# Expert stage of a GPS graph layer: a software pipeline over groups, and its second layer as three fp32r products

## The chip, the cores and the metric

The kernel runs on one core of a Trainium2 chip, as one program. The metric is the device time of one execution in microseconds (us): the median over the runs, beside one execution under the hardware profiler, whose trace all rows come from. Engines are written as in the profile: PE is TensorE's matmul, PEld its weight load, DVE is VectorE, ACT is ScalarE, POOL is GpSimd, SP is the engine that only issues DMAs here.

## The reference, cut to what matters

One layer of a graph network over 6250 nodes with 256 features: a message-passing branch and an attention branch, whose sum is `x2`, and then a mixture-of-experts block. The router picks two of eight experts once, from the mean over all nodes. So every node goes through the same two experts, and the block is, for a layer-normalised input `z`:

```python
h   = gelu(z @ W1[e] + b1[e])          # 256 -> 512, for each of the two experts e
out = sum(w[e] * (h @ W2[e] + b2[e]))  # 512 -> 256, weighted by the router
y   = layernorm(z' + out) * gamma + beta
result = x2 + y                        # z' is the normalised x2
```

The sums are asked for in fp32. Only the last part of the kernel, from the router on, matters here.

## The kernel before, in words

The phases before (normalisation, keys and values, attention, message passing with indirect DMAs of edges) and the router (`route_phase`) are left as they are. `route_phase` loads the two chosen experts, splits the first layer's weights `e1` into a high part (rounded to fp32r) and a low part (the rest), and scales the second layer's weights `e2` by the router's weights.

`moe_phase` then works through the nodes in groups of 500 (`GN`), each of four subtiles of 125 rows; twelve groups are full and the thirteenth has two subtiles (250 rows). `zT`, the transposed input, is in SBUF whole. For a group:

- ACT copies the group's slice of `zT` to the high part of `z_s` (L1948) and DVE subtracts it for the low part (L1978). This is issued in the group before.
- PE makes the hidden layer in eight tiles of 128 features (`TILES`): for each tile six fp32r matmuls with 500 moving columns (two halves of the contraction by the three products high-high, high-low, low-high of `PARTS`), into one of the four banks of `psF` (L2046).
- ACT applies gelu from `psF` into `hg` in fp32 (L1957).
- PE, two tiles behind (`BEHIND`), takes each gelu tile into the second layer: for each of the four subtiles one fp32 matmul, which the chip runs as two instructions with a weight load each, 256 columns, summed in `psN` over the eight tiles (L2057).
- DVE works by rows: it normalises `x2` into `y` (L1994, once the group's `x2` has been loaded), adds the second bias (L1998), makes the next group's `z_s` low part, adds `psN` (L2004), and does the last layer norm: statistics (L2007, L2011), a reciprocal square root by Newton steps (L122 to L132), scaling (L2016), gamma, beta and `x2` (L2020 to L2022).
- SP loads `x2` (L1929) when the former group's `y` is done, and stores `y` (L1932); then it waits for the store to land and raises `y_stored`:

```python
                sp.wait_ge(y_out, g * 16 + 16)
                sp.sem_inc(y_stored, 1)
```

There is one buffer each of `x2`, `y`, `hg` and `z_s`. Each engine has its own queue, written out by hand; they wait for each other by semaphores, and the group loop is a loop on each engine. POOL has no work in this stage.

Of the kernel before, what the change touches and what calls it, by code (L numbers as in the profile page):

```python
# [30 lines left out]
F32 = mybir.dt.float32  # L31
F32R = mybir.dt.float32r
# [111 lines left out]
def gps_layer(nc, io):  # L144

    with ExitStack() as whole:
# [69 lines left out]
        moe_phase(nc, io, sb, psum, sem, beat, accT, z_mv, e1, e2, e1b, zb2, x2_dram)  # L216
# [1671 lines left out]
def moe_phase(nc, io, sb, psum, sem, beat, zT, z_mv, e1, e2, e1b, zb2, x2_dram):  # L1888
# [5 lines left out]
    BEHIND = 2  # L1894
    with ExitStack() as ctx:
        gb = sb(ctx, "gb", [P, 2, D])
        z_s = sb(ctx, "z_split", [P, 2, K2, GN], F32R)
        hg = sb(ctx, "hg", [P, TILES, GN])
        x2 = sb(ctx, "x2m", [SUB, GS, D])
        y = sb(ctx, "ym", [SUB, GS, D])  # L1900
# [6 lines left out]
        psN = psum(ctx, "psN4", [P, GS, 512])  # L1907
        gb_in = sem(ctx, "gb_in")
        x2_in = sem(ctx, "x2_in")
        y_out = sem(ctx, "y_out")  # L1910
        y_stored = sem(ctx, "y_stored")
# [3 lines left out]
        f_saved = sem(ctx, "mf_saved")  # L1915
        n_ready = sem(ctx, "mn_ready")
# [211 lines left out]
```

## Time and profile before

| | |
|---|---|
| median of 3 runs | 2188.91 us (2184.91 to 2190.66) |
| the profiled execution: its time | 2193.41 us |
| the profiled execution: its span | 2191.6 us, mean granted TensorE clock 0.949 |
| expert stage (from the first DMA of `moe_phase` to the end) | 1792.66 to 2191.6 us, 398.9 us |

The span runs from the first to the last instruction on the core, and the execution's own time has 1.8 us more around it. Times inside the trace are given from the span's start.

### The profile page before, as it was taken

The numbers are of one execution on the slowest core, as the hardware profiler recorded it, in microseconds if no ns is written. First come the engines' busy times: TensorE is split into PE (matmuls) and PEld (weight loads), VectorE is DVE, ScalarE is ACT, GpSimd is POOL, SyncE is SP. The second block draws the span as 40 slices with busy tenths as digits, with TensorE's granted clock in tenths as the row PEclk, the third lists the DMA queues.
The fourth block names the chain that finished last, engine by engine and source line by source line (L and its number), as shares of the span: only waits on it lengthen the run. The fifth ranks groups of instructions, "written<-read, shape, count | busy, mean of one in ns | idle before, by whom it ended". The sixth has DMA issues, their size and how long they took to land. (4 is left out here: it accounts for less than half of the span.)

```text
span 2191.6 us, 33214 instructions
## 1 busy us (share of the span) xinstructions
PE 1763.2 (80%) x10036; PEld 1345.5 (61%) x10036; DVE 1126.3 (51%) x3044; ACT 556.7 (25%) x1043; POOL 894.8 (41%) x955
## 2 busy tenths in 40 slices
PE   1123888877989999899738999999999949899885
PEld 0012666644665566655626888888888837777774
DVE  5241333336766777667543555555555534445554
ACT  1121222222333323343111222222222222222221
POOL 3123777765777767777627433333330000000000
PEclk9999999997999999999968999999999969999998
DMA  3334555542433334433353333333331110111001
GB/s 99 119 118 163 148 151 151 147 122 81 117 116 110 113 107 126 117 108 107 105 171 104 111 93 107 103 103 94 90 90 53 51 63 19 37 37 33 31 30 38
DMA packets 128157, 212.69 MB, mean 97 GB/s; under 512 B 16079, under 2 KB 98419, under 8 KB 127859
## 3 DMA queue, kind: packets, MB, share of 16 engines
q0 software_dynamic: 39936, 109.11, 17.8%
q1 hardware_dynamic: 88179, 103.08, 14.3%
q8 instruction: 20, 0.33, 0.1%
q14 instruction: 22, 0.18, 0.0%
HBM read 166.89 MB, written 45.23 MB: 97 GB/s over the span
## 5 line engine op out<-in xcount | busy, mean ns | idle before, releaser
L860 POOL DMA_INDIRECT ring<-table_dram,stage x416 | 417.7, 1004 | 177.9 <-issue 115.9
L1741 PE MATMUL psF<-h_split,w_ih 128*128 128x500 f32 (+1 forms) x1872 | 426.8, 386 | 3.1 <-DVE h_split L1580 3.1
L1741 PEld LDWEIGHTS psF<-h_split,w_ih 128*128 128x128 f32 x1872 | 343.2, 190 | 68.2 <-DVE h_split L1580 3.5
L1502 POOL DMA_INDIRECT gnn_ring<-table_dram,gnn_stage x208 | 209.4, 1007 | 295.9 <-PE gnn_psG L1702 240.1
L533 POOL DMA_INDIRECT kv_ring<-table_dram,kv_stage x208 | 202.9, 975 | 69.9 <-issue 60.4
L2046 PE MATMUL psF<-z_split,e 128*128 128x500 f32 (+1 forms) x624 | 180.7, 437 | 56.3 <-DVE z_split L1978 56.3
L1183 PE MATMUL psF<-x1T,w 128*128 128x500 f32 (+1 forms) x416 | 195.1, 599 | 9.1 <-ACT x1T L927 8.7
L1195 PE MATMUL psN<-w,ffh 128*125 128x256 f32 x800 | 180.2, 384 | 17.3 <-DVE ya L1039 17.3
L2057 PE MATMUL psN<-e,hg 128*125 128x256 f32 x800 | 185.3, 379 | 0.0
L2046 PEld LDWEIGHTS psF<-z_split,e 128*128 128x128 f32 x624 | 128.1, 211 | 85.3 <-issue 57.7
L1195 PEld LDWEIGHTS psN<-w,ffh 128*125 128x125 f32 x800 | 149.2, 189 | 39.9 <-issue 18.3
L2057 PEld LDWEIGHTS psN<-e,hg 128*125 128x125 f32 x800 | 149.3, 187 | 24.0
L443 PE MATMUL psT<-ident,xnb 125*128 125x125 f32 x100 | 29.4, 435 | 149.2 <-DVE xnb L411 149.2
L1183 PEld LDWEIGHTS psF<-x1T,w 128*128 128x128 f32 x416 | 78.1, 196 | 85.8 <-issue 84.2
L1628 DVE TENSOR_TENSOR gi<-gi,gg 128x500 f32<-128x500 f32 (+1 forms) x52 | 34.3, 660 | 164.6 <-ACT gg L1477 164.6
L443 PEld LDWEIGHTS psT<-ident,xnb 125*128 125x128 f32 x100 | 15.8, 207 | 162.4 <-issue 143.0
L677 PE MATMUL psKV<-wkv,xT 128*125 128x512 f32 x200 | 100.5, 627 | 18.3 <-DVE vx L595 18.3
L1957 ACT ACTIVATE hg<-psF,e1b 128x500 f32<-128x500 f32 (+1 forms) x104 | 68.1, 661 | 178.4 <-PE psF L2046 178.1
L1477 ACT ACTIVATE gi<-psF,gnn_cols 128x500 f32<-128x500 f32 (+1 forms) x52 | 34.5, 663 | 285.8 <-PE psF L1741 285.8
L1712 PE MATMUL psF<-acc_split,w_rel 128*128 128x500 f32 x312 | 78.0, 408 | 35.3 <-DVE acc_split L1564 35.3
L1994 DVE TENSOR_SCALAR ym<-x2m,z_mv 125x256 f32<-125x256 f32 x50 | 17.3, 408 | 170.2 <-DMA x2m<-x_dram 170.2
L937 ACT ACTIVATE ffh<-psF,colb 128x500 f32<-128x500 f32 (+1 forms) x104 | 68.5, 661 | 118.5 <-PE psF L1183 116.9
(193 smaller groups left out, 2622.4 us busy)
## 6 DMA issues: line engine op xcount, KB each, us to landing
root_dram<-root SPq DMA_DIRECT2D x50, 250.0 KB, 2.8
root_tile<-root_dram SPq DMA_DIRECT2D x12, 1000.0 KB, 5.4
ring<-table_dram,stage POOLq DMA_INDIRECT x416
xin<-in_x SPq DMA_DIRECT2D x10, 625.0 KB
xn_dram<-xnb SPq DMA_DIRECT2D x10, 625.0 KB
table_dram<-xhl SPq DMA_DIRECT2D x10, 625.0 KB
xng<-xn_dram SPq DMA_DIRECT2D x12, 500.0 KB
s_dram<-yb SPq DMA_DIRECT2D x12, 500.0 KB
```

The costliest lines, as they stand in the source:

```text
L533: pool.indirect_dma_start(out=ring[:, h, c, :], out_offset=None, in_=io["table_dram"][:, :], in_offset=bass.IndirectOffsetOnAxis(ap=stage[ ...
L677: last = nc.tensor.matmul(psKV[0:SUB, j % 2, :], xT[:, j % 2, k, :], wkv[:, k, :], start=(k == 0), stop=(k == K2 - 1))
L860: pool.indirect_dma_start(out=ring[:, r, c, :], out_offset=None, in_=io["table_dram"][:, :], in_offset=bass.IndirectOffsetOnAxis(ap=stage[ ...
L937: nc.scalar.activation(ffh[:, s, 0:n], psF[:, bank, 0:n], ACT.Relu, bias=colb[:, B1 + s:B1 + s + 1]).then_inc(f_saved, 1)
L1183: last = nc.tensor.matmul(psF[:, bank, 0:n], w1[:, k, s * P:(s + 1) * P], x1T[:, k, 0:n], start=(k == 0), stop=(k == K2 - 1))
L1195: last = nc.tensor.matmul(psN[0:SUB, p, s % 2, :], ffh[:, k, s * SUB:(s + 1) * SUB], w2[:, k, :], start=(k == 0), stop=(k == FF // P - 1))
L1502: pool.indirect_dma_start(out=ring[:, r, c, :], out_offset=None, in_=io["table_dram"][:, :], in_offset=bass.IndirectOffsetOnAxis(ap=stage[ ...
L1712: last = nc.tensor.matmul(psF[:, m % F, 0:GN], w_rel[:, wp, k, m * P:(m + 1) * P], acc_s[:, xp, k, :], start=(k == 0 and (wp, xp) == PARTS ...
L1741: last = nc.tensor.matmul(psF[:, pos % F, 0:n], w_ih[:, wp, k, x * DH + m * P:x * DH + (m + 1) * P], h_s[:, xp, k, 0:n], start=(k == 0 and ...
L1957: nc.scalar.activation(hg[:, m, 0:n], psF[:, m % F, 0:n], ACT.Gelu, bias=e1b[:, m // HM, m % HM:m % HM + 1]).then_inc(f_saved, 1)
L2046: last = nc.tensor.matmul(psF[:, m % F, 0:n], e1[:, wp, m // HM, k, (m % HM) * P:(m % HM + 1) * P], z_s[:, xp, k, 0:n], start=(k == 0 and ...
L2057: last = nc.tensor.matmul(psN[0:SUB, j, 0:D], hg[:, m, j * SUB:(j + 1) * SUB], e2[:, m, :], start=(m == 0), stop=(m == TILES - 1))
```

## The change

`moe_phase` is written anew; nothing else is touched but one more buffer.

- `x2`, `y`, `z_s`, the second layer's sums `psN` and the split gelu outputs `hg_s` get two halves, used by even and odd groups. The loop (`groups_of`) takes two groups a turn, for five turns, and the last three groups are written out after it.
- PE makes the first layer of group g+1 while it does the second layer of group g: two tiles of the first, then one subtile of the second, and so on. Group 0's first layer stands alone ahead of the loop.
- The second layer's operands are split: `e2` once, ahead of the loop (ACT copies the high part, DVE subtracts for the low part), and each gelu tile: ACT copies `hg` to the high part (fp32r), and POOL subtracts for the low part. `hg` itself now has two buffers of one tile. For each subtile PE does 8 tiles by 3 products in fp32r, 24 matmuls of 256 columns, in one go.
- SP loads `x2` for group g+1 when group g-1 is done, and no longer waits for the store to land; DVE waits for the store of two groups earlier. `x2` of group 0 is now loaded ahead of `gb` (gamma and beta).
- The `z_s` parts are made two groups ahead, and the `psN` additions are of two subtiles each.

The diff, cut to its core (in the lines left out, buffers are renamed to their halves, and semaphores are declared):

```diff
         e2 = sb(whole, "e2", [P, 2 * DH // P, D])
+        e2_s = sb(whole, "e2_split", [P, 2, 2 * DH // P, D], F32R)
         e1b = sb(whole, "e1b", [P, 2, DH // P])
...
-    BEHIND = 2
+    PAIRS = GROUPS // 2 - 1
...
-        z_s = sb(ctx, "z_split", [P, 2, K2, GN], F32R)
-        hg = sb(ctx, "hg", [P, TILES, GN])
-        x2 = sb(ctx, "x2m", [SUB, GS, D])
-        y = sb(ctx, "ym", [SUB, GS, D])
+        z_s = sb(ctx, "z_split", [P, 2, 2, K2, GN], F32R)
+        hg = sb(ctx, "hg", [P, 2, GN])
+        hg_s = sb(ctx, "hg_split", [P, 2, 2, TILES, GN], F32R)
+        x2 = sb(ctx, "x2m", [SUB, 2, GS, D])
...
-        psN = psum(ctx, "psN4", [P, GS, 512])
+        psN = psum(ctx, "psN4", [P, 2, NP, 2, D])
...
+        def groups_of(eng, body):
+            with eng.Fori(0, PAIRS) as turn:
+                for half in range(2):
+                    body(turn * 2 + half, turn, half, GS, GS, GS)
+            subs = [GS] * GROUPS + [TAIL, 0, 0]
+            for g in range(2 * PAIRS, GROUPS + 1):
+                body(g, g // 2, g % 2, *subs[g:g + 3])
...
+            def load(g, half, ns):
+                sp.dma_start(x2[:, half, 0:ns, :], x2_dram[bass.ds(g * GN, ns * SUB), :].rearrange("(j p) d -> p j d", p=SUB)
+                             ).then_inc(x2_in[half], 16)
+            def body(g, turn, half, ns, next_ns, after_ns):
+                if next_ns:
+                    sp.wait_ge(y_ready, PRE + g * NP)
+                    load(g + 1, 1 - half, next_ns)
+                sp.wait_ge(y_ready, PRE + g * NP + ns // 2)
+                sp.dma_start(io["out"][bass.ds(g * GN, ns * SUB), :].rearrange("(j p) d -> p j d", p=SUB), y[:, half, 0:ns, :]
+                             ).then_inc(y_out[half], 16)
+            load(0, 0, GS)
...
-            def body(g, ns):
-                sp.wait_ge(y_ready, PRE + g * NP)
-                sp.dma_start(x2[:, 0:ns, :], x2_dram[bass.ds(g * GN, ns * SUB), :].rearrange("(j p) d -> p j d", p=SUB)
-                             ).then_inc(x2_in, 16)
-                sp.wait_ge(y_ready, PRE + g * NP + ns // 2)
-                sp.dma_start(io["out"][bass.ds(g * GN, ns * SUB), :].rearrange("(j p) d -> p j d", p=SUB), y[:, 0:ns, :]
-                             ).then_inc(y_out, 16)
-                sp.wait_ge(y_out, g * 16 + 16)
-                sp.sem_inc(y_stored, 1)
...
-            def z_highs(g, n):
-                act.wait_ge(f_ready, PRE + g * TILES)
-                nc.scalar.copy(z_s[:, 0, :, 0:n], zT[:, :, bass.ds(g * GN, n)]).then_inc(z_high, 1)
...
-            def body(g, ns, next_ns):
...
+            def z_highs(g, half, n):
+                act.wait_ge(f_ready, PRE + (g - 1) * TILES)
+                nc.scalar.copy(z_s[:, half, 0, :, 0:n], zT[:, :, bass.ds(g * GN, n)]).then_inc(z_high, 1)
+            def gelu(g, half, m, n):
+                act.wait_ge(f_ready, PRE + g * TILES + m + 1)
+                act.wait_ge(hg_low, PRE + g * TILES + m + 1 - 2)
+                nc.scalar.activation(hg[:, m % 2, 0:n], psF[:, m % F, 0:n], ACT.Gelu, bias=e1b[:, m // HM, m % HM:m % HM + 1]
+                                     ).then_inc(f_saved, 1)
+            def gelu_high(g, half, m, n):
+                act.wait_ge(f_saved, PRE + g * TILES + m + 1)
+                if m == 0:
+                    act.wait_ge(n_ready, PRE + (g - 1) * NP)
+                nc.scalar.copy(hg_s[:, half, 0, m, 0:n], hg[:, m % 2, 0:n]).then_inc(hg_high, 1)
+            def gelus(g, half, n, between=None):
+                for m in range(TILES + 1):
+                    if m < TILES:
+                        gelu(g, half, m, n)
+                    if m:
+                        gelu_high(g, half, m - 1, n)
+                    if m == 1 and between:
+                        between()
+            def body(g, turn, half, ns, next_ns, after_ns):
+                if next_ns:
+                    gelus(g + 1, 1 - half, next_ns * SUB,
+                          between=(lambda: z_highs(g + 2, half, after_ns * SUB)) if after_ns else None)
+            nc.scalar.copy(z_s[:, 0, 0, :, :], zT[:, :, 0:GN]).then_inc(z_high, 1)
+            nc.scalar.copy(z_s[:, 1, 0, :, :], zT[:, :, GN:2 * GN]).then_inc(z_high, 1)
+            nc.scalar.copy(e2_s[:, 0, :, :], e2[:]).then_inc(e2_high, 1)
+            gelus(0, 0, GN)
+            groups_of(act, body)
...
+        @block.gpsimd
+        def _(pool):
+            pool.sem_inc(hg_low, PRE)
+            def lows(g, half, n):
                 for m in range(TILES):
-                    act.wait_ge(f_ready, PRE + g * TILES + m + 1)
-                    if m == 0:
-                        act.wait_ge(n_ready, PRE + g * GS)
-                    nc.scalar.activation(hg[:, m, 0:n], psF[:, m % F, 0:n], ACT.Gelu, bias=e1b[:, m // HM, m % HM:m % HM + 1]
-                                         ).then_inc(f_saved, 1)
+                    pool.wait_ge(hg_high, g * TILES + m + 1)
+                    pool.tensor_tensor(hg_s[:, half, 1, m, 0:n], hg[:, m % 2, 0:n], hg_s[:, half, 0, m, 0:n].bitcast(F32),
+                                       ALU.subtract).then_inc(hg_low, 1)
+            def body(g, turn, half, ns, next_ns, after_ns):
                 if next_ns:
-                    z_highs(g + 1, next_ns * SUB)
-            z_highs(0, GN)
-            with act.Fori(0, GROUPS - 1) as g:
-                body(g, GS, GS)
-            body(GROUPS - 1, GS, TAIL)
-            body(GROUPS, TAIL, 0)
+                    lows(g + 1, 1 - half, next_ns * SUB)
+            lows(0, 0, GN)
+            groups_of(pool, body)
...
-                dve.wait_ge(x2_in, g * 16 + 16)
-                dve.wait_ge(y_stored, PRE + g)
+                dve.wait_ge(x2_in[half], turn * 16 + 16)
+                dve.wait_ge(y_out[half], PRE + turn * 16)
...
-                if next_ns:
-                    z_lows(g + 1, next_ns * SUB)
+                if after_ns:
+                    z_lows(g + 2, half, after_ns * SUB)
+                for p in range(ns // 2):
+                    dve.wait_ge(n_ready, PRE + g * NP + p + 1)
+                    nc.vector.tensor_tensor(pair(yh, p), pair(yh, p), psN[0:SUB, half, p, :, :], ALU.add).then_inc(n_saved, 1)
                 for j in range(ns):
-                    dve.wait_ge(n_ready, PRE + g * GS + j + 1)
-                    nc.vector.tensor_tensor(y[:, j, :], y[:, j, :], psN[0:SUB, j, 0:D], ALU.add).then_inc(n_saved, 1)
...
-            z_lows(0, GN)
-            with dve.Fori(0, GROUPS - 1) as g:
...
+            z_lows(0, 0, GN)
+            z_lows(1, 1, GN)
+            dve.wait_ge(e2_high, 1)
+            nc.vector.tensor_tensor(e2_s[:, 1, :, :], e2[:], e2_s[:, 0, :, :].bitcast(F32), ALU.subtract).then_inc(e2_low, 1)
+            groups_of(dve, body)
...
-            def body(g, ns):
-                n = ns * SUB
-                for turn in range(TILES + BEHIND):
-                    if turn < TILES:
-                        m = turn
-                        pe.wait_ge(z_low, g + 1)
-                        pe.wait_ge(f_saved, PRE + g * TILES + m + 1 - F)
-                        for k in range(K2):
-                            for wp, xp in PARTS:
-                                last = nc.tensor.matmul(psF[:, m % F, 0:n], e1[:, wp, m // HM, k, (m % HM) * P:(m % HM + 1) * P],
-                                                        z_s[:, xp, k, 0:n], start=(k == 0 and (wp, xp) == PARTS[0]),
-                                                        stop=(k == K2 - 1 and (wp, xp) == PARTS[-1]))
-                        last.then_inc(f_ready, 1)
-                    if turn >= BEHIND:
-                        m = turn - BEHIND
-                        pe.wait_ge(f_saved, PRE + g * TILES + m + 1)
-                        for j in range(ns):
-                            if m == 0:
-                                pe.wait_ge(n_saved, PRE + g * GS + j + 1 - GS)
-                            last = nc.tensor.matmul(psN[0:SUB, j, 0:D], hg[:, m, j * SUB:(j + 1) * SUB], e2[:, m, :],
-                                                    start=(m == 0), stop=(m == TILES - 1))
-                            if m == TILES - 1:
-                                last.then_inc(n_ready, 1)
...
+            def first_layer(g, half, m, n):
+                if m == 0:
+                    pe.wait_ge(z_low, g + 1)
+                pe.wait_ge(f_saved, PRE + g * TILES + m + 1 - F)
+                for k in range(K2):
+                    for wp, xp in PARTS:
+                        last = nc.tensor.matmul(psF[:, m % F, 0:n], e1[:, wp, m // HM, k, (m % HM) * P:(m % HM + 1) * P],
+                                                z_s[:, half, xp, k, 0:n], start=(k == 0 and (wp, xp) == PARTS[0]),
+                                                stop=(k == K2 - 1 and (wp, xp) == PARTS[-1]))
+                last.then_inc(f_ready, 1)
+            def second_layer(g, half, j):
+                if j == 0:
+                    pe.wait_ge(hg_low, PRE + g * TILES + TILES)
+                    pe.wait_ge(e2_low, 1)
+                if j % 2 == 0:
+                    pe.wait_ge(n_saved, PRE + g * NP + j // 2 + 1 - 2 * NP)
+                for m in range(TILES):
+                    for hp, wp in PARTS:
+                        last = nc.tensor.matmul(psN[0:SUB, half, j // 2, j % 2, :], hg_s[:, half, hp, m, j * SUB:(j + 1) * SUB],
+                                                e2_s[:, wp, m, :], start=(m == 0 and (hp, wp) == PARTS[0]),
+                                                stop=(m == TILES - 1 and (hp, wp) == PARTS[-1]))
+                if j % 2:
+                    last.then_inc(n_ready, 1)
+            def body(g, turn, half, ns, next_ns, after_ns):
+                for m in range(TILES):
+                    if next_ns:
+                        first_layer(g + 1, 1 - half, m, next_ns * SUB)
+                    if m % 2 and m // 2 < ns:
+                        second_layer(g, half, m // 2)
+            for m in range(TILES):
+                first_layer(0, 0, m, GN)
+            groups_of(pe, body)
```

## Rows read from the trace of the kernel before

**Rows 1.** Chain that ended last, in order of time, groups 1 and 2: start, us, what

```profile
1853.44 1.41 DVE ym L2004 x4
...
1865.37 6.38 DMA out<-ym
...
1872.33 6.88 DMA x2m<-x_dram
```

**Rows 2.** Timeline, groups 1 to 3, some PE, DVE and ACT instructions: start, us, engine line

```profile
1849.23 1.38 DVE L1994 TENSOR_SCALAR ym<-x2m,z_mv 125x256 f32<-125x256 f32 x4 [13.97 <-DMA x2m<-x_dram]
...
1853.66 5.79 PE L2046 MATMUL psF<-z_split,e 128*128 128x500 f32 x18 [4.88 <-DVE z_split L1978]
...
1870.08 1.70 PE L2046 MATMUL psF<-z_split,e 128*128 128x500 f32 x6
...
1873.16 1.71 PE L2046 MATMUL psF<-z_split,e 128*128 128x500 f32 x6
...
1879.55 1.38 DVE L1994 TENSOR_SCALAR ym<-x2m,z_mv 125x256 f32<-125x256 f32 x4 [14.21 <-DMA x2m<-x_dram]
...
1888.07 1.25 ACT L1957 ACTIVATE hg<-psF,e1b 128x500 f32<-128x500 f32 x2
```

**Rows 3.** Timeline of weight loads in message passing: fp32r, 500 columns, then 250

```profile
1605.26 8.01 PEld L1741 LDWEIGHTS psF<-h_split,w_ih 128*128 128x128 f32 x36
...
1750.82 8.47 PEld L1741 LDWEIGHTS psF<-h_split,w_ih 128*128 128x128 f32 x72
```

**Rows 4.** Groups by form: a weight load, ACT's copy, gelu: busy us, mean ns

```profile
L1741 PEld LDWEIGHTS psF<-h_split,w_ih 128*128 128x128 f32 x1872 | 343.2, 190 | 68.2 <-DVE h_split L1580 3.5
...
L1278 ACT CAST w_rel<-raw_rel 128x512 fp32r<-128x512 f32 x2 | 1.2, 617 | 12.4 <-DMA raw_rel<-in_w_rel 12.4
...
L1957 ACT ACTIVATE hg<-psF,e1b 128x500 f32<-128x500 f32 x96 | 64.4, 677 | 164.8 <-PE psF L2046 164.5
```

**Rows 5.** One line's durations, POOL subtraction in the first phase: min/median/max ns

```profile
L384 POOL TENSOR_TENSOR xhl<-xnb,xhl x50: 663/715/722, 45.1 to 179.0; 125x256 f16<-125x256 f32 x50
```

**Rows 6.** The same view for DVE, beside that POOL work and in the expert stage

```profile
L411 DVE TENSOR_SCALAR xnb<-xin,mv,rstd x50: 404/755/786, 44.2 to 177.1; 125x256 f32<-125x256 f32 x50
...
L1994 DVE TENSOR_SCALAR ym<-x2m,z_mv x50: 403/407/414, 1800.5 to 2178.1; 125x256 f32<-125x256 f32 x50
```

**Rows 7.** Timeline of that POOL and DVE work in one iteration

```profile
44.16 5.82 DVE L411 TENSOR_SCALAR xnb<-xin,mv,rstd 125x256 f32<-125x256 f32 x10 [0.26 <-DVE rstd L132]
...
45.09 6.67 POOL L384 TENSOR_TENSOR xhl<-xnb,xhl 125x256 f16<-125x256 f32 x10 [15.45 <-ACT xhl L428]
```

**Rows 8.** Line views of ACT's table loads and of z_split's copies

```profile
L1957 ACT ACT_TABLE_LOAD  x11: 1283/1283/1283, 1799.5 to 2098.4; - x11
...
L1948 ACT CAST z_split<-accT x13: 597/1014/1025, 1792.8 to 2147.8; 128x1000 fp32r x11, 128x1000 fp32r<-128x1000 f32 x1, 128x500 fp32r<-128x500 f32 x1
```

**Rows 9.** Timeline, start of the expert stage

```profile
1792.66 0.34 SPq L1924 DMA_DIRECT2D gb<-in_ffn_gb  x1
...
1793.36 0.34 SPq L1929 DMA_DIRECT2D x2m<-x_dram  x1
1795.21 1.20 DVE L1978 TENSOR_TENSOR z_split<-accT,z_split 128x1000 fp32r<-128x1000 f32 x1 [3.54 <-DMA gb<-in_ffn_gb]
...
1796.54 6.97 PE L2046 MATMUL psF<-z_split,e 128*128 128x500 f32 x18 [15.29 <-DVE z_split L1978]
1799.51 1.28 ACT L1957 ACT_TABLE_LOAD   x1 [5.65 <-PE psF L2046]
1800.49 1.38 DVE L1994 TENSOR_SCALAR ym<-x2m,z_mv 125x256 f32<-125x256 f32 x4 [4.09 <-DMA x2m<-x_dram]
```

**Rows 10.** Timeline, the last two subtiles to the end

```profile
2177.80 0.74 DVE L1994 TENSOR_SCALAR ym<-x2m,z_mv 125x256 f32<-125x256 f32 x2 [11.00 <-DMA x2m<-x_dram]
...
2187.13 0.28 SPq L1932 DMA_DIRECT2D out<-ym  x1
```

**Rows 11.** Windows of the expert stage's middle: busy us and count by engine, PEclk, DMA

```profile
1883.97:2098.60 214.63, 188.89 (x792) 157.58 (x793) 107.54 (x334) 53.20 (x71) 0.00 (x0) 0.93 0.10 33
```

More of the change, by code:

```diff
@@ L1885, in _, with moe_phase @@
             nc.tensor.matmul(psW[:], ones[:], wt[:], start=True, stop=True).then_inc(wb_ready, 1)
-def moe_phase(nc, io, sb, psum, sem, beat, zT, z_mv, e1, e2, e1b, zb2, x2_dram):
+def moe_phase(nc, io, sb, psum, sem, beat, zT, z_mv, e1, e2, e2_s, e1b, zb2, x2_dram):
     F = 4
@@ L1906, in moe_phase @@
         psF = psum(ctx, "psF4", [P, F, 512])
-        psN = psum(ctx, "psN4", [P, GS, 512])
+        psN = psum(ctx, "psN4", [P, 2, NP, 2, D])
         gb_in = sem(ctx, "gb_in")
-        x2_in = sem(ctx, "x2_in")
-        y_out = sem(ctx, "y_out")
-        y_stored = sem(ctx, "y_stored")
+        x2_in = [sem(ctx, f"x2_in{half}") for half in range(2)]
+        y_out = [sem(ctx, f"y_out{half}") for half in range(2)]
         z_high = sem(ctx, "z_high")
@@ L1915, in moe_phase @@
         f_saved = sem(ctx, "mf_saved")
+        hg_high = sem(ctx, "hg_high")
+        hg_low = sem(ctx, "hg_low")
+        e2_high = sem(ctx, "e2_high")
+        e2_low = sem(ctx, "e2_low")
         n_ready = sem(ctx, "mn_ready")
@@ L1971, in _, with z_lows @@
             dve.sem_inc(y_ready, PRE)
-            dve.sem_inc(y_stored, PRE)
+            for half in range(2):
+                dve.sem_inc(y_out[half], PRE)
             PER = 2 * GS + GS + GS + 1 + RSQRT_STEPS + GS + 2 * NP
             dve.wait_ge(gb_in, 16)
-            def z_lows(g, n):
+            def z_lows(g, half, n):
                 dve.wait_ge(z_high, g + 1)
-                nc.vector.tensor_tensor(z_s[:, 1, :, 0:n], zT[:, :, bass.ds(g * GN, n)], z_s[:, 0, :, 0:n].bitcast(F32),
+                nc.vector.tensor_tensor(z_s[:, half, 1, :, 0:n], zT[:, :, bass.ds(g * GN, n)], z_s[:, half, 0, :, 0:n].bitcast(F32),
                                         ALU.subtract).then_inc(z_low, 1)
-            def body(g, ns, next_ns, per):
-                step = Chain(dve, ystep, g * PER, per)
+            def body(g, turn, half, ns, next_ns, after_ns):
+                step = Chain(dve, ystep, g * PER, PER if ns == GS else None)
+                xh, yh = x2[:, half, :, :], y[:, half, :, :]
                 def pair(t, p):
@@ L2015, in body @@
                 for j in range(ns):
-                    step.start(nc.vector.tensor_scalar(y[:, j, :], y[:, j, :], mv[:, j, 0:1], rstd[:, j:j + 1],
+                    step.start(nc.vector.tensor_scalar(yh[:, j, :], yh[:, j, :], mv[:, j, 0:1], rstd[:, j:j + 1],
                                                        ALU.subtract, ALU.mult))
@@ L2062, in _ @@
-            with pe.Fori(0, GROUPS) as g:
-                body(g, GS)
-            body(GROUPS, TAIL)
+            def first_layer(g, half, m, n):
[8 more added lines that the diff above has]
+                last.then_inc(f_ready, 1)
@@ L2067, with body @@
+            def body(g, turn, half, ns, next_ns, after_ns):
+                for m in range(TILES):
[6 more added lines that the diff above has]
+            groups_of(pe, body)
 def kernel(**inputs):
```

28 lines of the change are left out of this document (12 added, 16 removed).

## The prediction

> **What bounds the kernel now.** The page's busy shares come first and mislead: PE is busiest over the whole span, but this change touches only the expert stage, the last 398.9 us. So I read that stage alone. In its windows PE is busy 188.9 of 214.6 us at a mean granted clock of 0.93 [rows 11]; this looks like PE's limit until one asks what the idle tenth waits for. The chain in order of time answers it: in each group it runs through DVE's work, then the store of `y` (6.38 us), then the load of `x2` (6.88 us), then DVE again [rows 1]. From L1994 to the next group's L1994 is 1879.55 - 1849.23 = 30.3 us [rows 2], and DVE works 1865.37 - 1849.23 = 16.1 us of it [rows 1, 2]; 14.2 us pass in the two DMAs and the hops between SP and DVE. PE turns once per 1873.16 - 1870.08 = 3.08 us, eight turns and so 24.7 us a group, and then waits some 4 to 5 us for DVE's `z_split` [rows 2], which DVE makes only after its wait for `x2`. The loop of DVE and DMAs is therefore the bound; PE has about 5.6 us of slack per group.
>
> **What is removed.** With two halves of `x2` and `y`, the load is issued about a group early, behind the former store, and DVE waits for a store of two groups back. Both DMAs together, 6.4 + 6.9 us even if one follows the other, fit in a period of 22 us. So 14.2 us leave DVE's loop: it is 16.1 us, and no longer sets the pace if nothing lengthens it by 6 us. The pace goes to the next latest: PE, or the new chain between ACT and POOL.
>
> **PE.** First layer: 36 fp32r matmuls of 500 columns take (8.01 - 0.19)/35 = 0.223 us each; of 250 columns (8.47 - 0.19)/71 = 0.117 [rows 3], where 0.19 is one load's own time [rows 4]. A new second-layer matmul has 256 columns and a load of 125: I take 0.1205: 0.117 and six columns more at (0.223 - 0.117)/250 each would be 0.1195 (bounds 0.117 if the load sets it, 0.123 for some loss where subtiles meet). A group is 48 x 0.223 = 10.7 plus 4 x 8 x 3 = 96 x 0.1205 = 11.6, together 22.3 us, against 24.7 before. PE now waits for nothing in between if the chain below keeps up, so I expect the higher clock level (2.4 GHz) throughout after the start, where the mean grant is 0.93 now.
>
> **ACT and POOL.** Per tile ACT does gelu and then copies the former tile to its high part; POOL subtracts; and `hg` has two buffers, so gelu of tile m+2 waits for POOL's tile m, whose copy stands just ahead of it on ACT: the two engines alternate. Behind a waiting gelu stand the next copy, for which POOL waits, and through it PE. A gelu takes 0.677 us [rows 4], 1.25 - 0.68 = 0.57 behind another ACT instruction [rows 2]; a copy 0.6 (617 ns for 512 columns) [rows 4]; a hop 0.1. POOL's subtraction of 128x500 is not in the trace: 256 columns take 663 ns alone [rows 5]. Scaled fully that is 1.30 for 500, and with a fixed part of 0.2 us, as an assumption, 1.1; I take 1.3, and 1.4 beside DVE's work (below). The trace doesn't bound it above well: the row has an fp16 operand and result, here everything is four bytes, so I keep twice 1.3 as the far end. The GPSIMD Engine Reference of the Trainium skill (section 3.1, elementwise accounting) gives 4497 ns for 2048 fp32 columns; by it, as an estimate, 500 columns take 1.1 us and the sum below falls by about 4 us, and no run here shows that.
>
> Does this chain keep up? S0, the group's first subtile on PE, waits for all eight POOL results. Once it starts, the next tile ready for ACT comes after S0 and tile 2: 2.89 + 1.34 + 0.2 = 4.4 us. From there to POOL's last: gelu 0.7, five links (copy, hop, POOL p, hop, gelu) of 1.37 + p, then copy and hops 0.8 and 2p. Period: 12.7 + 7p. With p = 1.4 it is 22.5, with PE alone 22.3; the two cross at p = 1.37. I take 22.5. ACT's other work, 1.0 us of `z_split` copy, stands behind the first copy while gelu waits for POOL, and is hidden there.
>
> **Table loads.** ACT reloaded its table 11 times, 1.28 us each, once per pass of its loop; now gelu runs ahead of the loop, so one is left. Would gelu and copy in turn cause loads? The last load is at 2098.4, while a copy ran at 2147.8 [rows 8] with gelu tiles after it: no.
>
> **DVE beside POOL.** DVE's instructions stay the same but for pairing. POOL was idle here and now works half the time. In the first phase DVE's L411 took 755 ns beside POOL's subtractions and 404 when alone; POOL's took 715 against 663 [rows 5, 6], and each did ten in 5.82 and 6.67 us side by side [rows 7]. So DVE pays up to 0.35 us, POOL 0.05. With 28 such instructions per group (19 large, 9 small) and POOL active half the time that is 5 us: 21 us, still under 22.5. If that cover fails, DVE is the bound (rival two).
>
> **Start.** `gb` is now behind `x2` on SP. DVE waits for `gb` before its first `z_split`; before, it came at 1795.21, and `x2` was in at 1800.4 [rows 9]. I take both in by 1800.4 plus a little, and PE's first matmul at 1802.0 instead of 1796.5 (lower bound: no change). Splitting `e2` (a copy and a subtraction of 2048 columns) ends long before S0 needs it. The first tile to gelu's table load took 1799.51 - 1796.54 = 2.97 us [rows 9]; so 1805.0, gelus to 1807.5, then six links of 2.77 and 0.7 + 2 x 1.4: S0 of group 0 at 1827.7. This un-overlapped fill is the pipeline's price.
>
> **Sum.** From there: the rest of group 0's turn 22.3 - 2.7 = 19.6; ten turns of 22.5 = 225.0; a turn whose first layer has 250 columns, 48 x 0.118 + 11.6 = 17.3: 2089.6. DVE's tail of that group 1865.37 - 1853.44 - 0.7 = 11.2 [rows 1] plus 1 for POOL; the last two subtiles 2187.13 - 2177.80 = 9.3, the store to the end 2191.6 - 2187.13 = 4.5 [rows 10]: 2115.6. That is 76.0 us less span; the profiled execution of 2193.41 becomes 2117.4. It lies 4.5 above the runs' median 2188.91, which becomes 2113. About 0.3% (6.6 us) can be told from no change.
>
> **Rivals.**
> 1. POOL is held up by DVE, not the other way. If each subtraction waits through most of a DVE instruction (407 ns for L1994 [rows 6]), 0.3 us, p is 1.7: the period is 24.6, +2.1 on ten turns and 8 x 0.3 in the fill, 2113 + 23 = 2136. For it: DVE has long two-input work; against: POOL lost only 0.05 beside L411. The page SBUF — State Buffer of the Trainium skill (Who interferes with whom) says that the two take their shared port pair whole, and the one that comes second blocks fully; the trace agrees for DVE's 755 ns, but not as a lock of whole instructions, since ten of each ran side by side. Chance 0.22.
> 2. DVE pays for all: 28 x 0.35 = 9.8, its loop is 25.9 and sets the pace: +3.4 on eleven turns, 2150. It needs POOL active all through DVE's work. Chance 0.07.
> 3. The other side: POOL needs far more for four-byte operands. Each 0.1 us of p costs 7 in ten turns and 0.8 in the fill, so the gain of 76 is gone at p = 1.4 + 0.97 = 2.4. At twice the scaled row, 2.6: 2113 + 94 = 2207, slower than before. Against: the row's work is the same subtraction with one operand of four bytes already [rows 5]. Chance 0.05.
> 4. The change doesn't speed the second layer: weight loads (190 ns each [rows 4]) don't hide behind 256 columns. Then 96 x 0.19 + 10.7 = 28.9 a group, +6.4 on eleven turns: 2184, no change. Against: loads and matmuls of 250 columns already come every 0.117 [rows 3]. Chance 0.02.
>
> **How the numbers follow.** The forecast, PE's pace or within 0.2 us of it, has 0.64; its own range is 2096 (`gb` not late, -5.5; matmuls at 0.117, -4; p = 1.1, -5; DVE not lengthened) to 2125 (p = 1.5 and 0.123). The range 2093 to 2158 takes in rivals 1 and 2. Faster by over 0.3% has forecast and rivals 1 and 2: 0.93; same: rival 4, 0.02; slower: rival 3, 0.05.
>
> **What would show it.** L1994 no longer waits for `x2`, and the former DMAs are off the chain; periods of 22 to 23 us; second-layer matmuls at 0.12; a granted clock of 1.0 from group 1 on; POOL's line at 1.3 to 1.4 us; one table load; DVE's two-input instructions longer. It is wrong if PE waits for POOL's result in each group for more than a microsecond (POOL slower than 1.6), if DVE's `psN` additions start late, or if the fill is much longer than 32 us.

## The result and the profile after

The changed kernel takes 2117.68 us (median of 4 runs, 2115.83 to 2119.54) against 2188.48 us for the kernel before in the same comparison: a ratio of 0.9678, 95% interval 0.9661 to 0.9695. That is 70.8 us less, where the prediction said 76 (2113). The profiled execution took 2115.83 us with a span of 2113.7.

The expert stage, counted from the first DMA that it issues to the end of the span, took 2191.6 - 1792.66 = 398.9 us before. After, it runs from 1788.17 to 2113.7: 325.5 us. So 73.4 of the 77.9 us between the two spans lie in the stage. The other 4.5 us lie ahead of it, in phases that the change doesn't touch, and they differ from run to run.

The page of the kernel after, a line of its part 4 (the chain that ended last, as shares of the span; "issue" is time for which the profile shows no wait):

```profile
issue 6%; POOL 6%; PE 2%; DVE 1%; ACT 0%; DMA 0%; POOLq 0%; SPq 0%; ACTq 0%; DVEq 0%
```

The DMAs of `x2` and `y`, which stood in the chain before [rows 1], are gone from it; POOL has come in. What does the stage look like in its middle? Windows of the kernel after (span; busy us and count on PE, PEld, DVE, ACT, POOL; PEclk; DMA share; GB/s):

```profile
1850.00:2050.00 200.00, 197.54 (x1266) 178.15 (x1265) 176.13 (x378) 90.64 (x150) 100.22 (x71) 1.00 0.15 46
```

PE is busy 197.54 of 200 us at a granted clock of 1.00, which is the level of 2.4 GHz; before it was nine tenths busy at a mean grant of 0.93 [rows 11]. PE is now busy nearly all the time, and the 2.5 us that are left have one cause. Waits of the kernel after from 1850 to 2060 (us in total, times, longest):

```profile
PE psN L2109 <- POOL hg_split L2007: 2.5, 8, 0.5
```

Once per group PE waits for POOL's last `hg_split`, 0.2 to 0.5 us by this view. So the chain of ACT and POOL still sets the period, some 0.5 us above PE's own work (experiment 4). DVE's L2046 (L1994 before) no longer waits for `x2`. One turn in the timeline of the kernel after, with some instructions of PE, POOL and DVE:

```profile
1911.25 2.57 PEld L2095 LDWEIGHTS psF<-z_split,e 128*128 128x128 f32 x12
...
1914.42 3.09 PE L2109 MATMUL psN<-e_split,hg_split 128*125 128x256 f32 x24 [0.17 <-POOL hg_split L2007]
...
1915.70 1.26 POOL L2007 TENSOR_TENSOR hg_split<-hg,hg_split 128x500 fp32r<-128x500 f32 x1 [1.41 <-ACT hg_split L1978]
1915.76 1.23 DVE L130 TENSOR_TENSOR tmp<-tmp,var 125x4 f32<-125x4 f32 x1
...
1917.24 2.58 PEld L2095 LDWEIGHTS psF<-z_split,e 128*128 128x128 f32 x12
...
1920.16 1.29 POOL L2007 TENSOR_TENSOR hg_split<-hg,hg_split 128x500 fp32r<-128x500 f32 x1 [3.20 <-ACT hg_split L1978]
1920.36 1.64 DVE L2073 TENSOR_TENSOR ym<-ym,gb 125x512 f32<-125x512 f32 x1
...
1922.79 2.57 PEld L2095 LDWEIGHTS psF<-z_split,e 128*128 128x128 f32 x12
...
1931.00 1.20 DVE L2028 TENSOR_TENSOR z_split<-accT,z_split 128x1000 fp32r<-128x1000 f32 x1 [0.25 <-DVE ym L2050]
1931.28 2.05 POOL L2007 TENSOR_TENSOR hg_split<-hg,hg_split 128x500 fp32r<-128x500 f32 x1 [1.49 <-ACT hg_split L1978]
```

A pair (two tiles of the first layer, one subtile of the second) takes 1922.79 - 1917.24 = 5.55 us where PE waits for nothing, and 1917.24 - 1911.25 = 5.99 us here, where it waits for POOL. Four pairs make the period of 22.7 to 22.8 us. The DVE and POOL lines are read below.

The front of the stage is the other place to look. The chain of the kernel after, in order of time (start, us, what), from the stage's start:

```profile
1788.55 6.87 DMA gb<-in_ffn_gb
...
1796.70 5.38 PE psF L2095 x12
...
1804.72 0.68 ACT hg L1970
1805.40 0.51 ACT hg_split L1978
...
1805.98 1.27 POOL hg_split L2007
...
1807.33 0.68 ACT hg L1970
```

And its timeline where the second layer begins:

```profile
1821.58 5.15 PE L2109 MATMUL psN<-e_split,hg_split 128*125 128x256 f32 x24 [6.65 <-POOL hg_split L2007]
```

The first matmul waits for `gb`; then gelu, copy and subtraction alternate, one tile in 1807.33 - 1804.72 = 2.61 us, and PE stands still 6.65 us before the first subtile at 1821.58, which is 33.4 us into the stage. That subtile takes 5.15 us, and later ones 3.0: the granted clock is 0.53 from 1821.5 to 1826.5, the level of 1.2 GHz, and 1.00 from 1826.5 on.

### The profile page after: what moved, and what is told of

Its sections match the earlier page's. It is cut to its first block and busy times, and to the rows that moved or that the text cites. A ratio compares the mean times of both kernels' runs of the same rounds, so it can differ in the third digit from the quotient of the medians.

```text
span 2113.7 us, 34098 instructions
## 1 busy us (share of the span) xinstructions
PE 1715.7 (81%) x10436; PEld 1326.5 (63%) x10436; DVE 1180.7 (56%) x3020; ACT 596.3 (28%) x1138; POOL 1032.4 (49%) x1059
## 5 line engine op out<-in xcount | busy, mean ns | idle before, releaser
L2007 POOL TENSOR_TENSOR hg_split<-hg,hg_split 128x500 fp32r<-128x500 f32 (+1 forms) x104 | 140.4, 1355 | 315.1 <-ACT hg_split L1978 315.1
L1184 PE MATMUL psF<-x1T,w 128*128 128x500 f32 (+1 forms) x416 | 190.7, 587 | 9.1 <-ACT x1T L928 8.7
L2095 PE MATMUL psF<-z_split,e 128*128 128x500 f32 (+1 forms) x624 | 147.3, 386 | 20.9 <-DVE z_split L2028 19.6
L2109 PE MATMUL psN<-e_split,hg_split 128*125 128x256 f32 x1200 | 153.0, 284 | 10.7 <-POOL hg_split L2007 10.6
L2109 PEld LDWEIGHTS psN<-e_split,hg_split 128*125 128x125 f32 x1200 | 149.4, 188 | 18.0 <-issue 12.9
L2095 PEld LDWEIGHTS psF<-z_split,e 128*128 128x128 f32 x624 | 112.8, 191 | 41.4 <-DVE z_split L2028 19.7
```

The source lines that it names most:

```text
L1184: last = nc.tensor.matmul(psF[:, bank, 0:n], w1[:, k, s * P:(s + 1) * P], x1T[:, k, 0:n], start=(k == 0), stop=(k == K2 - 1))
L2007: pool.tensor_tensor(hg_s[:, half, 1, m, 0:n], hg[:, m % 2, 0:n], hg_s[:, half, 0, m, 0:n].bitcast(F32), ALU.subtract).then_inc(hg_low, 1)
L2095: last = nc.tensor.matmul(psF[:, m % F, 0:n], e1[:, wp, m // HM, k, (m % HM) * P:(m % HM + 1) * P], z_s[:, half, xp, k, 0:n], start=(k == ...
L2109: last = nc.tensor.matmul(psN[0:SUB, half, j // 2, j % 2, :], hg_s[:, half, hp, m, j * SUB:(j + 1) * SUB], e2_s[:, wp, m, :], start=(m == ...
```

## The experiments

Ratios are against the kernel before on the same chip. "Into the stage" counts from the stage's first DMA of that run.

**1. The halves alone.** The kernel before, with two halves of `x2` and `y`, the load a group ahead and no wait for the store to land; nothing else.

```diff
-x2 = sb(ctx, "x2m", [SUB, GS, D])
+x2h = sb(ctx, "x2m", [SUB, 2, GS, D])
...
+                if next_ns:
+                    sp.wait_ge(y_ready, PRE + g * NP)
+                    load(g + 1, 1 - half, next_ns)
                 sp.wait_ge(y_ready, PRE + g * NP + ns // 2)
```

> The kernel before with one part of the change alone: two halves of x2 and y, the load of x2 a group ahead, no wait for the store. Theory A (store and load of 13 us inside DVE's loop were the bound, and PE is next): the period falls from 30.3 to PE's 24.7 us, twelve times 5.5 less, 2120 to 2130 us. Rival B (the gain comes from the cheaper second layer and from overlapping the two layers): little changes, above 2165 us.

Measured: 2117.97 us (2116.62 to 2119.30), ratio 0.9662 (0.9646 to 0.9678). This one part gives what the whole change gives (0.9678, and the two intervals overlap). Windows and timeline of this kernel:

```profile
1850.00:2050.00 200.00, 200.00 (x910) 170.34 (x909) 124.81 (x375) 60.72 (x81) 0.00 (x0) 1.00 0.14 41
```

```profile
1792.09 7.00 PE L2057 MATMUL psF<-z_split,e 128*128 128x500 f32 x18 [15.05 <-DVE z_split L1986]
1798.93 1.89 PE L2068 MATMUL psN<-e,hg 128*125 128x256 f32 x8
...
1865.62 1.20 DVE L1986 TENSOR_TENSOR z_split<-accT,z_split 128x1000 fp32r<-128x1000 f32 x1 [7.30 <-ACT z_split L1955]
...
1890.27 1.20 DVE L1986 TENSOR_TENSOR z_split<-accT,z_split 128x1000 fp32r<-128x1000 f32 x1 [7.51 <-ACT z_split L1955]
```

PE is never idle in the middle, and the period is 1890.27 - 1865.62 = 24.65 us: PE's eight turns of 3.08 [rows 2], with nothing between. The second layer begins 1798.93 - 1788.11 = 10.8 us into the stage, not 33.4.

**2. The change without the halves.** The kernel after, with one buffer of `x2` and `y`, store, wait and load in series as before.

```diff
-x2 = sb(ctx, "x2m", [SUB, 2, GS, D])
+x2 = sb(ctx, "x2m", [SUB, 1, GS, D])
...
+                sp.wait_ge(y_out, g * 16 + 16)
+                sp.sem_inc(y_stored, 1)
+                if next_ns:
+                    load(g + 1, 0, next_ns)
```

> The changed kernel with that one part undone: one buffer of x2 and y, store, wait for it, then load. Theory A: DVE's loop is 16.1 us of work, 4.4 of lengthening beside POOL and 14.2 of DMAs and hops, 34.7 us, and sets the pace again: about 2118 + 11 x 12 = 2249 us (2230 to 2265), slower than the kernel before. Rival B: PE's saving stays, about 2140 us.

Measured: 2221.99 us, ratio 1.0136 (1.0116 to 1.0157): 1.4% slower than before, and below the range expected. The chain of this kernel:

```profile
1887.86 6.04 DMA out<-ym
1894.14 6.58 DMA x2m<-x_dram
1902.06 0.42 DVE ym L2043
```

The period, from L2026 at 1872.94 to 1904.17, is 31.2 us: DVE, store, load, DVE, as in the kernel before [rows 1], about 1 us longer. The rest of the loss is in the fill: DVE comes to group 1's L2043 at 1869.86, 82.0 us into the stage, and to its counterpart 1849.23 - 1792.66 = 56.6 before [rows 2, 9]. So without the halves the pipeline and the three products gain nothing; I had expected a period of 34.7 because DVE would pay its whole 5 us. But most of POOL's work now falls where DVE waits for DMAs: from 1850 to 2060 DVE is busy for 23 of POOL's 74 us.

**3. The pipeline in fp32.** The kernel after, without the splits of `hg` and `e2`: the second layer is fp32, and POOL is idle.

```diff
-                    for hp, wp in PARTS:
-                        last = nc.tensor.matmul(psN[0:SUB, half, j // 2, j % 2, :], hg_s[:, half, hp, m, j * SUB:(j + 1) * SUB],
-                                                e2_s[:, wp, m, :], start=(m == 0 and (hp, wp) == PARTS[0]),
-                                                stop=(m == TILES - 1 and (hp, wp) == PARTS[-1]))
+                    last = nc.tensor.matmul(psN[0:SUB, half, j // 2, j % 2, :], hg[:, half, m, j * SUB:(j + 1) * SUB],
+                                            e2[:, m, :], start=(m == 0), stop=(m == TILES - 1))
```

> The changed kernel with the second layer in fp32 as before (gelu straight into a buffer of eight tiles in two halves, no split, POOL idle). Theory A: PE's group is 8 x 1.34 + 64 x 0.2175 = 24.6 us against 22.8, +20 us over eleven groups; the fill is about 10 us shorter, since no tile waits for POOL: 2128 us (2122 to 2134). So the three products are worth some 10 us net. Rival B: the fp32r products bring most of it, and this is above 2150 us.

Measured: 2129.52 us, ratio 0.9712 (0.9696 to 0.9728); periods 24.7 us, as in experiment 1. Windows of this kernel:

```profile
1850.00:2050.00 200.00, 200.00 (x909) 170.39 (x908) 121.57 (x359) 50.65 (x72) 0.00 (x0) 1.00 0.14 41
```

It is slower than experiment 1 by 0.0050 of the time before, 11 us: the second layer begins 24.6 us into the stage in place of 10.8, and no turn is shorter. Some 5 us of that delay are `gb` behind `x2`, which isn't the pipeline: PE starts 9.0 us into the stage here and 4.0 in experiment 1. The pipeline over groups by itself costs the rest, some 6 us. The three products, added to it, bring 0.9712 - 0.9678 = 0.0034, about 7 us, by the ratios, and 338.2 - 325.5 = 12.7 us by the two profiled stages, of which the first is from the slowest of its four executions and the second from the fastest.

**4. Four gelu buffers.** `hg` had two, so gelu waits for POOL's subtraction of two tiles back.

```diff
+    HB = 4
...
-hg = sb(ctx, "hg", [P, 2, GN])
+hg = sb(ctx, "hg", [P, HB, GN])
-                act.wait_ge(hg_low, PRE + g * TILES + m + 1 - 2)
+                act.wait_ge(hg_low, PRE + g * TILES + m + 1 - HB)
```

> The changed kernel with four gelu buffers instead of two, so that ACT runs ahead of POOL. Theory A (the remaining 0.5 us per group and the long fill are the alternation of ACT and POOL): the period falls from 22.8 to PE's 22.3 us, 5.5 us in all, and group 0's second layer starts about 8 us earlier: 2104 us (2100 to 2108). Rival C (POOL's own rate beside DVE holds PE up): the period stays and only the fill gains, 2109 to 2111 us.

Measured: 2104.56 us, ratio 0.9606 (0.9593 to 0.9619). The timeline of this kernel:

```profile
1814.66 3.11 PE L2110 MATMUL psN<-e_split,hg_split 128*125 128x256 f32 x24 [1.16 <-POOL hg_split L2008]
...
1853.55 1.20 DVE L2029 TENSOR_TENSOR z_split<-accT,z_split 128x1000 fp32r<-128x1000 f32 x1 [0.24 <-DVE ym L2051]
...
1875.84 1.20 DVE L2029 TENSOR_TENSOR z_split<-accT,z_split 128x1000 fp32r<-128x1000 f32 x1 [0.25 <-DVE ym L2051]
```

The second layer begins 25.8 us into the stage (33.4 before this edit), PE waits 1.16 us there and not 6.65, the first subtile takes 3.11, and the period is 22.3: PE's sum of the prediction, though POOL's mean rose to 1.47 us. From 1850 to 2050 PE is busy all 200 us. The alternation of ACT and POOL is no longer PE's limit.

**5. `gb` ahead of `x2`.**

```diff
-            load(0, 0, GS)
             sp.dma_start(gb[:], io["ffn_gb"]).then_inc(gb_in, 16)
+            load(0, 0, GS)
```

> The changed kernel with gb loaded ahead of x2, as before the change. Theory A (the late gb delays the first matmul by 4.6 us, and nothing hides it): 2113 us (2111 to 2115). Rival: the fill is set by something else, and it stays within 1 us of 2117.7.

Measured: 2114.75 us, ratio 0.9646 (0.9632 to 0.9660). The timeline of this kernel:

```profile
1791.49 0.34 SPq L1951 DMA_DIRECT2D gb<-in_ffn_gb  x1
...
1795.50 4.95 PE L2095 MATMUL psF<-z_split,e 128*128 128x500 f32 x11 [15.02 <-DVE z_split L2028]
```

PE starts 4.0 us into the stage and not 8.5, and the stage is 321.1 us long, 4.4 less. Against the changed kernel the ratio falls by 0.0032, 7 us, and the median by 2.9; the size rests on the profile.

**6. Both.** Edits 4 and 5 together.

> Both: four gelu buffers, and gb ahead of x2. Theory A: the two gains add, 2099 us (2095 to 2104). If they overlap in the fill: 2104 us.

Measured: 2098.55 us (2096.95 to 2103.09), ratio 0.9573 (0.9560 to 0.9586), the fastest version here. The stage is 306.7 us, and the second layer begins 21.2 us into it.

**7. POOL's work twice.** Each subtraction is made a second time. A single execution.

```diff
+                    pool.wait_ge(hg_once, g * TILES + m + 1)
+                    pool.tensor_tensor(hg_s[:, half, 1, m, 0:n], hg[:, m % 2, 0:n], hg_s[:, half, 0, m, 0:n].bitcast(F32),
+                                       ALU.subtract).then_inc(hg_low, 1)
```

> The changed kernel with POOL's subtraction done twice in series per tile (same result). Theory A (the period is the larger of PE's 22.3 and 12.7 + 7p, p being POOL's time per tile): p about 2.75 us, period 32 us, fill 11 us longer: 2220 us (2200 to 2240), slower than the kernel before. Rival: POOL's time lies beside PE's, and it costs under 30 us.

Measured: 2248.74 us, above the range expected, with periods of about 34 us. The two instructions take 1.36 + 1.34 = 2.70 us, so that 12.7 + 7p gives 31.6. The rest is on PE; its timeline in this kernel:

```profile
1950.68 2.99 PE L2113 MATMUL psN<-e_split,hg_split 128*125 128x256 f32 x24
...
1965.64 5.46 PE L2113 MATMUL psN<-e_split,hg_split 128*125 128x256 f32 x24 [9.24 <-POOL hg_split L2011]
```

After 9.24 us of idleness the same 24 matmuls take 5.46 us, not 2.99; the granted clock is 0.51 in these 5.46 us and 1.00 from 1950 to 1954. The sum had no term for that; with it, 31.6 + 5.46 - 2.99 is 34.1.

**8. POOL's subtraction in two halves of 250 columns.** A single execution.

```diff
+                    for c in range(2):
+                        s = slice(c * (n // 2), (c + 1) * (n // 2))
+                        last = pool.tensor_tensor(hg_s[:, half, 1, m, s], hg[:, m % 2, s], hg_s[:, half, 0, m, s].bitcast(F32),
+                                                  ALU.subtract)
```

> The changed kernel with POOL's subtraction in two instructions of half the columns (same result). Theory D (a POOL and a DVE instruction that both need the shared port exclude each other for a whole instruction): DVE's longest delays, 1.1 us on a 0.16 us instruction (the multiply at line 130) and 0.95 us on the gamma and beta additions, fall to about the length of the shorter POOL instruction, 0.5 to 0.7 us. Rival E (they share bandwidth): DVE's delays stay as long in total, spread as before. The time rises with POOL's 0.1 to 0.4 us more per tile, by 5 to 25 us.

Measured: 2136.70 us; a half takes 815 ns in the mean, p is 1.63, and the periods are 24.0 to 24.2 (12.7 + 7 x 1.63 = 24.1). What it was for stands in the timeline of this kernel:

```profile
1948.86 1.43 POOL L2010 TENSOR_TENSOR hg_split<-hg,hg_split 128x250 fp32r<-128x250 f32 x2 [1.28 <-ACT hg_split L1979]
1949.05 0.57 DVE L132 TENSOR_TENSOR rstd<-rstd,tmp 125x4 f32<-125x4 f32 x1
1949.65 0.65 DVE L129 TENSOR_TENSOR tmp<-rstd 125x4 f32<-125x4 f32 x1
1950.34 0.16 DVE L130 TENSOR_TENSOR tmp<-tmp,var 125x4 f32<-125x4 f32 x1
```

DVE's four-column instructions, 0.16 us alone, took 1.23 beside a whole subtraction and take 0.57 and 0.65 beside half ones. The wait is as long as what is left of POOL's instruction, as theory D has it. But more instructions wait (L122 and L123, 0.17 us alone, take up to 0.64 here), so that the total is nearly what it was, as rival E has it: DVE's work per group is 162.98/200 x 24.1 = 19.7 us against 20.0.

**9. One product of three.** The second layer's other two products are left out; ACT and POOL do all their work. A single execution.

```diff
-                    for hp, wp in PARTS:
+                    for hp, wp in PARTS[:1]:
```

> The changed kernel with only the high by high product in the second layer (leaves two of three products out; the splits are still made). PE's group would be 10.7 + 32 x 0.12 = 14.6 us. Theory A (ACT with POOL and DVE stand close behind PE): the period is 10.8 + 7p = 20.6 us or DVE's 20.5, about 2097 us. Rival: PE alone sets the pace, about 2035 us.

Measured: 2106.15 us, periods of 22.3 to 22.6, 22.4 in the mean, where theory A said 20.6: a miss, though PE alone doesn't set the pace. PE loses 64 x 0.12 = 7.7 us of work per group, and the period hardly moves. Windows, a wait and PE's timeline of this kernel:

```profile
1850.00:2050.00 200.00, 151.81 (x707) 127.63 (x706) 189.10 (x396) 91.75 (x152) 99.89 (x71) 0.87 0.15 46
```

```profile
PE psF L2095 <- DVE z_split L2028: 7.5, 8, 1.4
```

```profile
1888.41 2.06 PE L2109 MATMUL psN<-e_split,hg_split 128*125 128x256 f32 x8 [4.54 <-POOL hg_split L2007]
1890.27 4.66 PE L2095 MATMUL psF<-z_split,e 128*128 128x500 f32 x12
...
1895.70 2.89 PE L2095 MATMUL psF<-z_split,e 128*128 128x500 f32 x12
```

PE waits some 4.5 us for POOL in each group, and 0.9 us for DVE's `z_split`. DVE is busy 189.10 of 200 us and in this stretch waits for no other engine, so DVE sets the pace: 189.10/200 x 22.4 = 21.2 us of work per group, and 1.2 us of short gaps between its instructions. Theory A had DVE as its second case, at 20.5 us. The run therefore doesn't show that the chain of ACT and POOL could hold the period by itself. Part of what PE saves comes back as 4.66 us in place of 2.89 for the matmuls after the wait.

**10. Three products without the pipeline.** Experiment 1's order within a group, the second layer four tiles behind the first, four gelu buffers and the split.

```diff
-    BEHIND = 2
+    BEHIND = 4
...
+                            for hp, wp in PARTS:
+                                last = nc.tensor.matmul(psN[0:SUB, j, 0:D], hg_s[:, hp, m, j * SUB:(j + 1) * SUB], e2_s[:, wp, m, :],
```

> The kernel of a1 (the order of before, with halves of x2 and y) with the three fp32r products put into that order: second layer four tiles behind in the same group, four gelu buffers, POOL's subtraction, no layer-to-layer pipeline over groups. Theory A (the pipeline over groups is not what pays; PE's work per group is 48 x 0.223 + 96 x 0.119 = 22.1 us, and the second layer of group 0 need not wait for all of its gelu tiles): period 22.2 us against 24.65 in a1, 12.5 x 2.4 = 30 us less than a1: 2089 us (2085 to 2095), faster than the 2098.6 of the pipeline with four gelu buffers. Rival F (without the pipeline over groups POOL's 1.3 to 2 us per tile comes between the layers in each group): period 24 us or more, 2110 us.

Measured: 2112.90 us, ratio 0.9637 (0.9624 to 0.9651), periods of 24.0: a miss. Windows, waits and DVE's timeline of this kernel:

```profile
1850.00:2050.00 200.00, 187.68 (x1202) 170.43 (x1201) 190.55 (x381) 87.15 (x145) 93.43 (x69) 1.00 0.14 42
```

```profile
PE psF L2089 <- DVE z_split L2016: 12.3, 8, 1.6
```

```profile
1921.43 1.25 DVE L129 TENSOR_TENSOR tmp<-rstd 125x4 f32<-125x4 f32 x1
1922.72 1.24 DVE L130 TENSOR_TENSOR tmp<-tmp,var 125x4 f32<-125x4 f32 x1
...
1924.20 1.13 DVE L132 TENSOR_TENSOR rstd<-rstd,tmp 125x4 f32<-125x4 f32 x1
1925.37 1.23 DVE L129 TENSOR_TENSOR tmp<-rstd 125x4 f32<-125x4 f32 x1
```

PE waits for DVE's `z_split`, 1.5 us in each group, and never for POOL: DVE is busy 190.55 of 200 us, waits for no other engine, and sets the pace. Rival F's numbers came out, but not by its reason. A run of four-column instructions that takes 0.2 us apiece meets POOL's subtractions back to back and waits through four of them. This is the prediction's second rival, in another kernel, as in experiment 9.

## Why the prediction was right, and where it was off

**The bound.** That DMAs and DVE in series were the limit, and that buffering takes the DMAs out of the loop, is shown from both sides: the halves alone give the whole gain (experiment 1), and the rest without them gives none (experiment 2).

**PE's term.** 22.3 us per group was right: 22.2 to 22.3 where nothing holds PE up (experiment 4). Its two terms were each a little off, and cancel, which is luck. By the weight loads, as the prediction counts, the 24 matmuls of a subtile come every (3.02 - 0.19)/23 = 0.123 us, where 0.1205 was taken, and the 12 of the first layer every (2.58 - 0.19)/11 = 0.217, where 0.223 was taken: 48 x 0.217 + 96 x 0.123 = 22.2. By the starts of the matmuls themselves it is 0.227 and 0.118, with the same sum.

**ACT and POOL.** 12.7 + 7p came out for two values of p: 22.4 for the mean of 1.39 us over the whole stage (POOL's group by form, below) and 22.7 for the 1.43 from 1850 to 2060, where the period is 22.8; and 24.1 for 1.63 (24.0 to 24.2). For 2.70 it gives 31.6 where 34 was measured, and needs the slow subtile's 2.5 us beside it. Rival 1 needed p = 1.7; DVE does hold POOL up, but by 1.43 - 1.26 = 0.17 us in the mean. Rival 3 fell with POOL's 1.26 to 1.27 us alone. Rival 4 fell with 3.0 us for 24 matmuls, 0.12 each.

```profile
L2007 POOL TENSOR_TENSOR hg_split<-hg,hg_split 128x500 fp32r<-128x500 f32 x96 | 133.2, 1393 | 305.8 <-ACT hg_split L1978 305.8
```

**Table load.** There is one, as said, but ahead of the first tile at 1792.03, where ACT had nothing to do, so the 1.28 us put on the path weren't paid.

**The sizes.** From the first subtile of group 0 to the last one of group 11 the prediction gave 2089.6 - 1827.7 = 261.9 us; measured, 2088.8 - 1821.6 = 267.2. Of the 5.3 us, 2.6 are ten turns that are 0.26 longer, and 2.2 are the first subtile at the lower clock, for which there was no term. The fill was 33.4 us, where 35.0 was said, and the tail behind group 11 24.9 for 26.0. Together the stage came out 2.6 us longer than the sum. That the profiled execution still took 2115.8 us, and not more than the 2117.4 forecast for it, is luck: the phases ahead of the stage took 4.5 us less.

**DVE beside POOL: the sum was right, the reason wrong.** DVE's work per group is 176.13/200 x 22.76 = 20.0 us; with POOL idle (experiment 3: 121.57 of 200 us at 24.7) it is 15.0. The 5 us were predicted. But they were put as up to 0.35 us on each of 28 instructions, and the trace was said not to show a lock of whole instructions. It does: in the timeline of the kernel after, four columns on L130 take 1.23 us, from just after POOL's start to POOL's end; L2073 takes 1.64 in place of 0.69; and the other way round POOL takes 2.05 us when DVE's L2028 of 1.20 has come first. DVE's groups by form in the kernel after, 1850 to 2060 (busy us, mean ns):

```profile
L2073 DVE TENSOR_TENSOR ym<-ym,gb 125x512 f32<-125x512 f32 x20 | 33.5, 1674 | 0.7
L2050 DVE TENSOR_TENSOR ym<-ym,zb 125x256 f32<-125x256 f32 x36 | 22.6, 687 | 0.3
L2046 DVE TENSOR_SCALAR ym<-x2m,z_mv 125x256 f32<-125x256 f32 x36 | 21.0, 645 | 0.5 <-issue 0.2
...
L2072 DVE TENSOR_TENSOR ym<-ym,gb 125x512 f32<-125x512 f32 x20 | 13.8, 689 | 0.3
...
L2059 DVE BATCH_NORM_STATS2 st<-ym 125x6 f32<-125x256 f32 x36 | 12.6, 412 | 0.0
L2056 DVE TENSOR_TENSOR ym<-ym,psN 125x512 f32<-125x512 f32 x18 | 12.3, 685 | 13.6 <-PE psN L2109 13.6
```

L2072 and L2073 are the same operation; L2073 always meets POOL, and pays 1.0 us each time, 2 us per group. The other 3 us are one long wait of about 1 us each on L2050, L2046 and L130: one in four of L2050 (0.42 us alone, up to 1.51) and of L2046 (0.40, up to 1.38), one in three of L130. So five or so waits of a microsecond make the 5 us, not 28 small ones, and that the sums agree is luck. The statistics (L2059) and the addition with an operand from PSUM (L2056) run beside POOL at their own times. The length of the wait follows POOL's instruction (experiment 8). The rule of the Trainium skill, SBUF — State Buffer (Who interferes with whom), is that whichever of the two comes second waits for the other's whole instruction, and that a DVE instruction with at most one input from SBUF stays out of it only outside the modes that use both ports, which `tensor_scalar` can enter. It agrees with these lines, L2046 with its single input tensor included. DVE still waits 13.6 us in nine groups for PE here, 1.5 us a group, so the second rival stayed off; in experiments 9 and 10 it came about.

What misled the prediction is the reading of the first phase: ten of each ran from 44.16 to 51.76 [rows 7], 7.6 us, where ten turns of 0.66 and 0.40 one after the other would be 10.7. Only seven of the ten ran beside a subtraction. One of these pairs in the timeline of the kernel before:

```profile
46.41 0.72 POOL L384 TENSOR_TENSOR xhl<-xnb,xhl 125x256 f16<-125x256 f32 x1
46.52 0.76 DVE L411 TENSOR_SCALAR xnb<-xin,mv,rstd 125x256 f32<-125x256 f32 x1
```

DVE's instruction starts 0.11 us after POOL's and ends 46.52 + 0.76 - 46.41 - 0.72 = 0.15 us after POOL's end; the other six end so too, and the pairs come every 0.68 us. In the kernel after, an L2046 of 1.37 us, begun just behind a subtraction of 1.28, also ends 0.15 us after POOL's end. So it was the same wait behind a shorter instruction: a delay of 0.35 us behind POOL's 0.72, and of 1.0 behind its 1.28. The 10.7 added up two durations that, one after the other, lap over by 0.66 + 0.40 - 0.68 = 0.38 us.

**What the prediction didn't ask: whether all three parts are needed.** It priced the fill rightly, but only against the old loop. Against the halves alone the balance up to the end of group 11's second layer is: experiment 1 needs 2090.96 - 1788.11 = 302.9 us, the changed kernel 300.6. The changed kernel begins its second layer 22.6 us later (33.4 against 10.8) and is 24.8 us faster from there (267.2 against 292.0). The 1.9 us per group that the three products save are paid back to the pipeline's fill. Where that fill goes is shown: 7.6 us of it to the alternation over two `hg` buffers (experiment 4), 4.4 to `gb` in the queue behind `x2` (experiment 5). With both mended (experiment 6) the fill is 21.2 us, and the version is faster than the halves alone by 0.9662 - 0.9573 = 0.0089 of the time before, 19 us.

## What to carry to other kernels

Free the bound loop of its transfers first, and measure that alone: here two halves of a buffer were worth as much as the whole rewrite. A software pipeline pays its fill once and earns per turn, so work out fill against turns (here 22.6 us against twelve turns of some 2 us), and give each hand-over between two engines that alternate enough buffers that neither waits for the other. When GpSimd gets two-input work, count DVE's instructions that meet it, the tiny ones too, and price each meeting by the length of GpSimd's instruction: here `tensor_tensor` with both inputs in SBUF and `tensor_scalar` waited, the statistics and the addition from PSUM didn't. Cutting GpSimd's instruction in two shortened each wait, but not the total (experiment 8).

## What the runs showed of the hardware beyond that

- After a wait, PE ran slower for some microseconds: 24 matmuls took 5.15 us after 6.65 us of idleness and 5.46 after 9.24, where they take 3.0 in a busy stretch; after 4.54 us, 12 of the first layer took 4.66 for 2.89. The granted clock was 0.53, 0.51 and 0.59 in these stretches, at or near the level of 1.2 GHz. After the 0.2 to 0.5 us waits of the changed kernel they took 3.1, and the granted clock stayed at 1.00.
- A run of 24 fp32r matmuls of 256 columns, each with a weight load of 125 columns, takes 3.0 us, 0.12 us apiece, though the record of one load by itself is 0.19 us.
- Splitting POOL's subtraction costs POOL: two halves take 1.63 us in the mean against 1.39 for one, though each stands in DVE's way for a shorter time.
